# A state-space scan step: the first addition in two pieces, and three side products handed from GpSimd to TensorE and VectorE

## The edit

Five things. VectorE adds `U` in three operations instead of two: the first half's addition is cut at column 256. A new semaphore, `h_pool_done`, releases GpSimd's product after the first of the three. The skip term is no longer made by GpSimd: TensorE adds it into `Y` ahead of a unit's first contraction, by a product with a diagonal matrix. The gate becomes one operation of VectorE that reads `Y`, in the place of the addition of the skip term, and GpSimd's two operations for it go. The second bias becomes a matmul against ones, and GpSimd's operations for it go. The tables of steps are remade, most entries by zero to three steps, some by more.

```diff
             def scan_step(m, t):                       # GpSimd
                 pool.wait_ge(a_ready, exps(T, 0))
-                pool.wait_ge(h_done, H_CREDIT + HALVES * (T - 1) + 1)
+                pool.wait_ge(h_pool_done, T)
 ...
             def scan_step(m, t):                       # VectorE
 ...
                 dve.wait_ge(y_done, T + 1)
+                if T:
+                    dve.wait_ge(v_pool_done, T)
+                dve.wait_ge(u_ready, HALVES * T + 1)
+                cols = slice(0, POOL_COLS)
+                tt(HR[:, t % H_RING, 0, cols], V[:, 0, cols], u_bank(T, 0)[:, cols], ALU.add).then_inc(h_pool_done, 1)
                 for e in range(HALVES):
+                    cols = slice(POOL_COLS if e == 0 else 0, PH * D)
                     dve.wait_ge(v_done, HALVES * T + e + 1)
-                    if e == 0 and T:
-                        dve.wait_ge(v_pool_done, T)
                     dve.wait_ge(u_ready, HALVES * T + e + 1)
-                    tt(HR[:, t % H_RING, e], V[:, e], u_bank(T, e)[:, :], ALU.add).then_inc(h_done, 1)
+                    tt(HR[:, t % H_RING, e, cols], V[:, e, cols], u_bank(T, e)[:, cols], ALU.add).then_inc(h_done, 1)
 ...
-            def y_add(v):                              # VectorE
+            def gate(v):
                 c = back(dve, "dve", v)
                 dve.wait_ge(y_done, Y_CREDIT + unit(v) * TU + (halves(v)[-1] + 1) * Q)
-                c.done(tt(tile(v).YG[:, hs(v)], tiles(Y[:, :])[:, hs(v)], XD[:, unit(v) % GATES, hs(v)], ALU.add))
+                c.done(tt(tile(v).YM[:, hs(v)], tiles(Y[:, :])[:, hs(v)], SZ[:, unit(v) % GATES, hs(v)], ALU.mult))
 ...
             def scan_y(m, t):                          # TensorE
 ...
+                if t == 0:
+                    for h in range(T2):
+                        for k in range(K2):
+                            mm(Y[:, h * D + k * 128:h * D + (k + 1) * 128], XCT[:, k, h * 128:(h + 1) * 128],
+                               DIAG[:, k, :], start=(h == 0 and k == 0), stop=False, skip_group_check=True)
 ...
             def out_mm(h, k0, k1):                     # TensorE
 ...
+                    if k0 == 0:
+                        mm(dst, ONES[:], B2P[:], start=True, stop=False)
                     for k in range(k0, k1):
-                        mm(dst, HH[:, k, h * 128:(h + 1) * 128], W2[:, k, :], start=(k == 0), stop=False)
+                        mm(dst, HH[:, k, h * 128:(h + 1) * 128], W2[:, k, :], start=False, stop=False)
 ...
-            def skip_x(h):                             # GpSimd: gone, with gate(h) and add_b2(h)
-                    last = tt(XD[:, n % GATES, h], PKX[:, h], DPB[:], ALU.mult)
-            def gate(h):
-                    last = tt(YM[:, h], YG[:, h], SZ[:, v % GATES, h], ALU.mult)
-            def add_b2(h):
-                    last = tt(tile(v).H1B[:, h], tile(v).H1[:, h], B2B[:], ALU.add)
```

Some of the remade tables:

```diff
-POOL_LATE = {"w": 14, "xd0": 14, "xd1": 14, "r1_xb0": 14, "r1_xb1": 17, "cl0": 17, "cl1": 17, "lo_xb0": 18,
-             "lo_xb1": 18, "r1_dt": 21, "lo_dt": 25}
-POOL_BACK = {"ymul0": 1, "ymul1": 3, "rs": 9, "h1b0": 9, "h1b1": 11, "permute": 12}
+POOL_LATE = {"w": 16, "r1_xb0": 19, "r1_xb1": 19, "cl0": 19, "cl1": 19, "lo_xb0": 21, "lo_xb1": 23, "r1_dt": 23,
+             "lo_dt": 25}
+POOL_BACK = {"rs": 9, "permute": 12}
-PE_HALF = {"yT": 17, "wo": 19, "hnT": 25, "s": 31}
+PE_HALF = {"yT": 16, "wo": 24, "hnT": 30, "s": 31}
```

More of the change, by code:

```diff
@@ L65 @@
     "dve": ["carry", "cv1", "cv2", "cv3", "wl", "dt"],
-    "pool": ["w", "xd", "r1_xb", "cl", "lo_xb", "r1_dt", "lo_dt"],
+    "pool": ["w", "r1_xb", "cl", "lo_xb", "r1_dt", "lo_dt"],
 }
@@ L70 @@
     "act": ["yT", "hnT"] + [f"hid{c}" for c in range(HC)] + ["gelu"],
-    "dve": ["yadd", "h1", "st", "ag", "ve", "hn", "sm", "qm", "out"],
-    "pool": ["ymul", "rs", "h1b"],
-}
[L81 to L85, removed]
@@ L101 @@
[L101 to L105, removed]
+    "dve": ["gate", "h1", "st", "ag", "ve", "hn", "sm", "qm", "out"],
+    "pool": ["rs"],
+}
+PE_EARLY = {"embT": 22, "h0": 24, "xnT": 31}
+PE_LATE = {"xm0": 0, "xm1": 2, "z0": 5, "z1": 5, "dt0": 7, "dt1": 8, "bt": 9, "bc": 11, "xt": 13}
+PE_BACK = {"yT": 2, "wo0": 5, "wo1": 7, "hnT": 9, "s": 14, "hid0": 15, "hid1": 16, "hid2": 17, "hid3": 18,
+           "hid4": 19, "hid5": 20, "hid6": 20, "hid7": 22, "q": 25, "out1a": 26, "out1b": 27, "out1c": 27,
+           "out1d": 28, "out0a": 28, "out0b": 28, "out0c": 28, "out0d": 29}
@@ new lines @@
+PE_HALF = {"yT": 16, "wo": 24, "hnT": 30, "s": 31}
+ACT_EARLY = {"embT": 24, "h0": 26}
+ACT_LATE = {"xnT": 0, "xm": 3, "cv0": 3, "silu": 7, "dtx": 11, "na": 11, "e": 11, "bc": 13, "xt": 14, "hi_xb": 14,
+            "ln": 15, "mid_xb": 19, "hi_dt": 21, "mid_dt": 23}
+ACT_BACK = {"store": 0, "yT": 3, "hnT": 11, "hid0": 17, "hid1": 17, "hid2": 18, "hid3": 19, "hid4": 20, "hid5": 20,
+            "hid6": 22, "hid7": 24, "gelu": 25}
+ACT_HALF = {"yT": 20, "hnT": 29}
+DVE_EARLY = {"st1": 27, "xa": 28, "st2": 28, "xn": 30}
@@ new lines @@
+DVE_LATE = {"carry": 1, "cv1": 5, "cv2": 6, "cv3": 7, "wl": 18, "dt": 20}
+DVE_BACK = {"gate": 1, "h1": 8, "hn": 9, "columns": 13, "sm": 15, "qm": 28, "out": 31}
+DVE_HALF = {"gate": 17, "h1": 26, "hn": 29, "sm": 31}
+POOL_EARLY = {"gather": 7, "rs1": 29, "hres0": 29, "hres1": 29, "rs2": 30}
+POOL_LATE = {"w": 16, "r1_xb0": 19, "r1_xb1": 19, "cl0": 19, "cl1": 19, "lo_xb0": 21, "lo_xb1": 23, "r1_dt": 23,
+             "lo_dt": 25}
+POOL_BACK = {"rs": 9, "permute": 12}
+POOL_FILL = {"cs1": 10, "cs2": 15, "cs3": 25, "cs0": 28}
@@ L107 @@
+POOL_HALF = {"rs": 29}
+SP_LATE = {"hi": 14, "mid": 14, "lo": 18, "hi_dt": 18, "mid_dt": 21, "lo_dt": 25, "rows0": 26, "decay0": 27,
+           "decay1": 27}
+SP_NEXT = {"rows1": 5}
 LORA_SLOT = 12
@@ L139, in build @@
         ACOL = sb("ACOL", [128, 2])
-        DPB = sb("DPB", [128, D])
+        DIAG = sb("DIAG", [128, K2, 128])
         BDT1 = sb("BDT1", [128, D])
         B1C = sb("B1C", [128, HC])
-        B2B = sb("B2B", [128, D])
+        B2P = sb("B2P", [128, D])
         SCL = sb("SCL", [128, 1])
@@ L180, in build @@
         SZ = sb("SZ", [128, GATES, T2, D])
-        XD = sb("XD", [128, GATES, T2, D])
         RM = sb("RM", [128, PH, Q, D], BF16)
@@ L190, in build @@
         V = sb("V", [128, HALVES, PH * D])
-        YG = sb("YG", [128, T2, D])
         YM = sb("YM", [128, T2, D])
@@ L195, in build @@
         H1 = sb("H1", [128, T2, D])
-        H1B = sb("H1B", [128, T2, D])
         BST = sb("BST", [128, T2, 6])
@@ L209, in build @@
         HH = sb("HH", [128, HC, TOK])
-        QM = YG[:, 0, :]
+        QM = sb("QM", [128, TOK])
         OUT = H1
-        Tile = namedtuple("Tile", "YG YM YT H1 H1B BST BMV BVE BRS HN HNT SM QM")
-        whole_tile = Tile(YG[:], YM[:], YT[:], H1[:], H1B[:], BST[:], BMV[:], BVE[:], BRS[:], HN[:], HNT[:], SM[:], QM)
-        half_tile = Tile(H0[:], XA[:], XNT[:], DEX, DW, ST[:, 0], MV[:, 0], VE[:, 0], RS[:, 0], PKX, XCT[:],
+        Tile = namedtuple("Tile", "YM YT H1 BST BMV BVE BRS HN HNT SM QM")
+        whole_tile = Tile(YM[:], YT[:], H1[:], BST[:], BMV[:], BVE[:], BRS[:], HN[:], HNT[:], SM[:], QM[:])
+        half_tile = Tile(XA[:], XNT[:], DEX, ST[:, 0], MV[:, 0], VE[:, 0], RS[:, 0], PKX, XCT[:],
                          PK[:, XW:XW + TOK], PK[:, XB:XB + TOK])
@@ L244, in build @@
         h_done = sem("h_done")
+        h_pool_done = sem("h_pool_done")
         y_done = sem("y_done")
@@ L382, in build @@
                  (WDTB[:], wdtb), (WC2[:], wc2), (BDT1[:], bdt),
-                 (OWN[:], own), (HALF[:], half), (ACOL[:, 0:1], alog), (DPB[:], row(dp, DPB)), (SEL[:], sel)]
+                 (OWN[:], own), (HALF[:], half), (ACOL[:, 0:1], alog), (DIAG[:], dp), (SEL[:], sel)]
         BACK_WEIGHTS = [(WOUT[:], wout), (W1[:], w1), (W2[:], w2), (B1C[:], b1), (MASKQ[:], maskq),
-                        (B2B[:], row(b2, B2B)), (SCL[:], row(scale, SCL))]
+                        (B2P[:], b2), (SCL[:], row(scale, SCL))]
         block = ctx.enter_context(nc.Block())
@@ L561, in softplus_fix @@
                 return step
-            def skip_x(h):
[L565 to L568, removed]
-                    last = tt(XD[:, n % GATES, h], PKX[:, h], DPB[:], ALU.mult)
-                    if h == T2 - 1:
-                        c.done(last)
-                return step
             def split_mid(all_cols, name, part):
@@ L581, in step @@
                         c.after("act", f"hi_{name}")
-                        if name == "xb":
-                            c.after("pool", "xd")
                     last = tt(PK[:, cols], PK[:, cols], HI[:, cols], ALU.subtract)
@@ L621, in fill_cs @@
                 last.then_inc(cs_filled, 1)
-            def gate(h):
[L625 to L628, removed]
-                    last = tt(YM[:, h], YG[:, h], SZ[:, v % GATES, h], ALU.mult)
-                    if h == T2 - 1:
-                        c.done(last)
-                return step
-            def add_b2(h):
```

(45 more changed lines are left out.)

## The computation

```python
def step(h, inp):                              # 256 steps, one after the other
    dt_t, xc_t, B_t, C_t = inp
    A_bar = jnp.exp(A * dt_t[..., None])
    h = A_bar * h + xc_t[..., None] * B_t[:, None, :]
    y_t = jnp.einsum('bdn,bn->bd', h, C_t) + xc_t * Dp      # skip term: xc_t * Dp
    return (h, y_t)
...
y = jnp.swapaxes(ys, 0, 1) * jax.nn.silu(z)                 # gate
y = jnp.einsum('bsd,ed->bse', y, W_out)
return y + residual
...
h = jax.nn.gelu(h, approximate=False)                       # feed-forward layer
out = jnp.einsum('bsh,oh->bso', h, W2) + scale * jnp.einsum('bsh,boh->bso', h, m2) + b2   # second bias
```

## Where the time went without the edit

| what | value |
| --- | --- |
| time, median of 3 runs | 908.36 us (899.98 to 908.7) |
| profiled execution: its time | 905.26 us |
| its span on the slowest core | 903.4 us |
| VectorE busy | 754.7 us, 84% |
| TensorE matmul busy | 720.5 us, 80% |
| ScalarE busy | 496.0 us, 55% |
| GpSimd busy | 373.9 us, 41% |
| of it the scan products, `V<-AR,HR` 128x256 | 255 operations, 194.1 us |
| of it the skip term, `XD<-PK,DPB` 128x256 | 16 operations, 13.9 us |
| of it the gate, `YM<-YG,SZ` 128x256 | 14 operations, 12.3 us |
| of it the second bias, `H1B<-H,B2B` 128x256 | 14 operations, 11.5 us |
| TensorE, last product, `BA<-W,HH` 128x256 | 240 matmuls, mean 409 ns |
| stretch 400 to 500 us: VectorE, TensorE, GpSimd busy | 92.84, 85.25, 47.02 us |

### One profiled run, no edit

How to read it: one execution, slowest core, us unless ns; L and a number is a source line. 1 busy time by engine, 2 the same in 40 slices (tenths; PEclk the granted TensorE clock), 3 DMA queues, 4 the chain that set the end, 5 groups by cost and what they waited for, 6 DMA issues and landing times. The chain is left out here.

```text
span 903.4 us, 15602 instructions; the slowest of 8 cores (881.7 to 903.4 us)
## 1 busy us (share of the span) xinstructions
PE 720.5 (80%) x5042; PEld 353.0 (39%) x5042; DVE 754.7 (84%) x1324; ACT 496.0 (55%) x833; POOL 373.9 (41%) x473
## 2 busy tenths in 40 slices
PE   1616867887987888787897898897897888789898
PEld 0402411243443444343443453443443443324367
DVE  2135899999999989999989988999989988899851
ACT  1414655456665847466745856465755856345632
POOL 4041364336443554345433653345433552342310
PEclk9856967688999989999989988998989988988998
DMA  7064032500243123401242123301243123400000
GB/s 184 23 134 60 4 79 41 73 4 21 77 64 52 30 59 51 71 4 27 74 66 41 30 60 60 62 5 28 70 60 50 27 59 52 67 3 1 3 12 12
DMA packets 61906, 42.86 MB, mean 47 GB/s; under 512 B 25760, under 2 KB 57600, under 8 KB 60416
## 3 DMA queue, kind: packets, MB, share of 16 engines
q1 hardware_dynamic: 59440, 37.13, 21.8%
q10 hardware_dynamic: 1872, 4.20, 1.6%
q0 software_dynamic: 512, 0.53, 0.3%
HBM read 22.37 MB, written 19.40 MB: 46 GB/s over the span
## 5 line engine op out<-in xcount | busy, mean ns | idle before, releaser
L742 ACT ACTIVATE AR<-DT,ACOL 128x512 f32<-128x512 f32 x510 | 324.0, 690 | 287.2 <-PE DT L1414 286.4
L1147 DVE TENSOR_TENSOR HR<-V,U 128x512 f32<-128x512 f32 x512 | 326.7, 678 | 67.4 <-PE U L1394 52.0
L684 POOL TENSOR_TENSOR V<-AR,HR 128x256 f32<-128x256 f32 x255 | 194.1, 761 | 388.2 <-DVE HR L1147 233.1
L1139 DVE TENSOR_TENSOR V<-AR,HR 128x256 f32<-128x256 f32 x510 | 346.9, 719 | 1.3 <-ACT AR L742 1.1
L1394 PE MATMUL U<-RM,LS 18*128 18x256 bf16 x1024 | 109.3, 294 | 117.1 <-DVE HR L1147 107.2
L1429 PE MATMUL Y<-HR,CS 128*32 128x256 f32 x2048 | 182.0, 431 | 1.5 <-issue 1.5
L1414 PE MATMUL DT<-DTR,SEL 128*128 128x512 bf16 x510 | 171.0, 417 | 4.8 <-DMA DTR<-rows_x 3.0
L1394 PEld LDWEIGHTS U<-RM,LS 18*128 18x128 bf16 x1024 | 29.8, 94 | 220.8 <-DVE HR L1147 154.6
L1414 PEld LDWEIGHTS DT<-DTR,SEL 128*128 128x128 bf16 x510 | 31.6, 99 | 131.3 <-issue 91.0
L1429 PEld LDWEIGHTS Y<-HR,CS 128*32 128x32 f32 x2048 | 42.5, 113 | 63.8 <-issue 63.5
L1365 PE MATMUL BA<-W,HH 128*128 128x256 f32 x240 | 66.5, 409 | 0.0
(11 more groups left out here) (140 smaller groups left out, 742.7 us busy)
## 6 DMA issues: line engine op xcount, KB each, us to landing
RM<-rows_x SPq DMA_DIRECT2D x64, 144.0 KB
LS<-rows_b SPq DMA_DIRECT2D x64, 72.0 KB
rows_x<-HI SPq DMA_DIRECT2D x16, 192.0 KB, 2.3
rows_x<-MID SPq DMA_DIRECT2D x16, 192.0 KB, 2.3
rows_x<-LO SPq DMA_DIRECT2D x16, 192.0 KB, 2.4
DTR<-rows_x SPq DMA_DIRECT2D x96, 32.0 KB, 6.3
W<-in_w ACTq DMA_DIRECT2D x2, 1024.0 KB, 8.0
rows_b<-HI SPq DMA_DIRECT2D x16, 96.0 KB, 2.2
```

Of the source, the lines that this page charges most:

```text
L684: tt(V[:, 0, cols], AR[:, T % A_RING, 0, cols], HR[:, (t - 1) % H_RING, 0, cols], ALU.mult).then_inc(v_pool_done, 1)
L742: return nc.scalar.activation(dst, src, func, **kw)
L1139: tt(V[:, e, cols], AR[:, T % A_RING, e, cols], HR[:, (t - 1) % H_RING, e, cols], ALU.mult).then_inc(v_done, 1)
L1147: tt(HR[:, t % H_RING, e], V[:, e], u_bank(T, e)[:, :], ALU.add).then_inc(h_done, 1)
```

## On the chip

Faster: a run takes 5.5% less time than it did.

| what | before | after |
| --- | --- | --- |
| time, median of 4 runs each | 904.17 us | 853.94 us (852.32 to 855.35) |
| ratio, 95% interval | | 0.9449 (0.9373 to 0.9524) |
| span of the profiled execution | 903.4 us | 850.5 us |
| VectorE busy | 754.7 us | 708.3 us |
| GpSimd busy | 373.9 us | 339.7 us |

The account below looks back on a forecast made before the run. The prediction took VectorE to bound the kernel, busy for 92.84 us between 400 and 500 us. Its terms, 40 + 20 - 16 - 6 = 38 us less, gave 870 us, with 845 to 894 as the range.

Parts of the forecast that it names:

- The overlap with GpSimd's own scan product: VectorE's product pairs: GpSimd's product released after half the first addition saves 0.25 us in about 20 of 32 steps, 40 us.
- All losses to such overlaps: All 255 pairs of VectorE's products: 366.5 us instead of some 258, so about 109 us lost beside GpSimd.
- Two for one cost 0.06 us more a step, 16 us in all: VectorE's third addition: two 256-column operations replace one of 512 columns, costing 0.06 us a step, 16 us in all.
- The hand-over of GpSimd's side products: GpSimd loses 44 side operations: 20 us saved, about 12 from less slowed VectorE products, some 8 from additions' waits.
- TensorE's added matmuls: TensorE gains four small and two 256-column matmuls a unit, 11 us in all; later `U` costs 6 us.
- The rival: TensorE sets a step's pace, freed time becomes waiting for `U`: about 925 us; slower by over 1% had chance 0.08.

## Review

### Why the prediction was right in the main and wrong in some of its terms

The main cause is that GpSimd runs beside VectorE's products much less than before. Each of these products reads two operands from SBUF and is held up while GpSimd computes; in all they took 366.5 us before the change and 316.4 us after it. About half of the gain came from releasing GpSimd's own scan product early: with the cut addition and the early release alone the kernel took 884.08 us, a ratio of 0.9716 (0.9664 to 0.9767). The other half came from taking the three side products away from GpSimd: with that alone it took 882.54 us, a ratio of 0.9697 (0.9658 to 0.9736).

A product of VectorE that starts while GpSimd is at work ends only after GpSimd's operation. In the kernel before, VectorE's timeline and GpSimd's show it at one place:

```profile
446.81 2.22 DVE L1139 TENSOR_TENSOR V<-AR,HR 128x256 f32<-128x256 f32 x2
```

```profile
446.46 0.73 POOL L684 TENSOR_TENSOR V<-AR,HR 128x256 f32<-128x256 f32 x1 [1.65 <-DVE HR L1147]
447.14 1.34 POOL L598 TENSOR_TENSOR LO<-PK,MID 128x512 bf16<-128x512 f32 x1
```

GpSimd's two operations end at 448.48 us and VectorE's pair, 1.01 us when it runs alone, at 449.03 us, 0.55 us later, about the 0.60 us at which 512-column operations follow each other. The additions, with one operand in PSUM, take no notice. Durations of all 512 of them in the kernel before (minimum, median, maximum in ns), and under them those of the products:

```profile
L1147 DVE TENSOR_TENSOR HR<-V,U x512: 671/675/690, 73.5 to 874.3; 128x512 f32<-128x512 f32 x171
```

```profile
L1139 DVE TENSOR_TENSOR V<-AR,HR x510: 405/677/1644, 75.9 to 873.1; 128x256 f32<-128x256 f32 x85, 128x512 f32<-128x512 f32 x85
```

The Trainium skill, SBUF — State Buffer, section Who interferes with whom, says that a VectorE instruction with two SBUF inputs contends with a GpSimd instruction that reads SBUF, and that one with at most one SBUF input does not (outside modes with two ports). The traces agree: additions within 671 to 690 ns, products from 405 to 1,644 ns.

The forecast was 870 us, a gain of 38 us; the change gave 853.94 us against 904.17 us. Point by point:

- **The overlap with GpSimd's own scan product was put at 40 us, from 0.25 us in 20 of 32 steps of each unit.** Right as VectorE's time, too high as the kernel's. Compared with a kernel that has the cut addition but the late release, the early release took 39.6 us off the products (367.3 to 327.7 us; the 256-column one 602 to 461 ns). The kernel went from 906.92 to 884.08 us, by their ratios (1.0014 and 0.9716) some 27 us. Part of what VectorE saved came back as waiting for TensorE's `U`, which rose from 40.3 to 60.9 us. The step took each microsecond saved on VectorE for one of the kernel.
- **All losses to such overlaps were put at 109 us**, by holding 366.5 us against pairs of 1.01 us. That mixes two ways of counting: in the 366.5 us the two products of a pair, which overlap, are counted separately, in the 1.01 us they are counted once. With both counted once the products took 346.9 us, so some 89 us were lost. The sum of the forecast did not use this figure. The kernel before:

```profile
L1139 DVE TENSOR_TENSOR V<-AR,HR 128x256 f32<-128x256 f32 x510 | 346.9, 719 | 1.3 <-ACT AR L742 1.1
```

- **"Two for one cost 0.06 us more a step, 16 us in all".** This step failed. The 16 us are there as busy time: with the cut alone VectorE was busy for 16.8 us longer. They are not there as time: that kernel took 906.92 us, a ratio of 1.0014 (0.9971 to 1.0058). Waits in front of the additions fell by 14.6 us of the 16.8, the one for TensorE's `U` from 52.0 to 40.3 us. That is the slowest core; over all eight cores the mean span rose by 7.7 us, so the cut is not free on each of them. The forecast charged the added work as if VectorE never waited, though it had the 67.4 us of such waits at hand. For release and cut together it came to 24 us, and 26 us were measured: that this fits is luck, for two terms were too high and of opposite sign.
- **The hand-over of GpSimd's side products was put at 20 us: 12 from slower products, 8 from late ones.** The mechanism was right, the size too small. With the hand-over alone the products took 13.8 us less (366.5 less 352.7) and the waits for GpSimd's late product fell by 11.8 us (14.9 to 3.1). The kernel took 882.54 us, some 28 us less with TensorE's new matmuls already paid, where the forecast had 20 less 6: most of what it fell short by lies here. That GpSimd's time is the reason, and not the shorter chain from gate to output projection, was shown by putting idle operations of the same size back on GpSimd, whose results nobody reads, with cut, release and hand-over in place and the tables of before: the time rose from 856.07 to 882.12 us, the ratio from 0.9447 to 0.9768.
- **TensorE's added matmuls were put at 11 us busy, and 6 us of time through a later `U`.** Busy time was about twice that, 10.9 + 9.5 + 0.7 = 21.1 us for the diagonal products and the bias products, in TensorE's groups of the kernel after:

```profile
L1388 PE MATMUL Y<-DIAG,XCT 128*128 128x128 f32 x64 | 10.9, 324 | 1.3 <-DVE YM L1023 1.3
...
L1323 PE MATMUL BA<-B2P,ONES 128*128 128x256 f32 x30 | 9.5, 399 | 0.0
...
L1323 PE MATMUL FB<-B2P,ONES 128*128 128x256 f32 x2 | 0.7, 431 | 0.9 <-ACT HH L702 0.9
```

  Each of these products counts as two matmuls in the trace (64 for 32, 32 for 16); the forecast counted six a unit. Their price in time is not settled. The kernel with cut, release, hand-over and idle GpSimd operations differs from the one with cut and release alone mainly by these matmuls and the gate in one operation: 0.9768 (0.9683 to 0.9854) against 0.9716 (0.9664 to 0.9767), about 5 us more, with intervals that overlap. The wait for `U`, 52.0 us before and 56.7 us after, does not show it, as cut and release move that wait by more.
- **The rival, that TensorE sets the pace and the time rises to about 925 us**, did not come. TensorE has room: its matmuls fill 88.12 us of the stretch from 400 to 500 us after, 85.25 before, and VectorE still fills more, 95.73 us. Its mechanism is there in part: some 21 us of what the early release freed turned into waiting for `U`.
- **The remade tables** were given no term, and with the rest of the change none can be measured: 856.07 us with the tables of before, 853.94 us with the new ones, ratios 0.9447 and 0.9449, each to within about 1%. With the addition whole, however, the new tables took 868.09 us and the old ones 882.54 us, with waits for `U` of 44.2 instead of 58.1 us. Why the cut takes that gain away wasn't tried.
- **TensorE's clock** was given no term either, and it rose: the mean granted clock of the profiled core was 0.886 before and 0.930 after. Cores with a mean between 0.915 and 0.925 can be compared: their median span was 885.5 us before, 869.8 us with cut and release alone, 872.8 us with the hand-over alone, and 854.0 us with both, under the tables of before. So at an equal clock some 31 us are there of the 43 us by which the mean span of all cores fell (895.3 to 852.2), and the rest goes with the rise. The idle GpSimd operations lowered the mean of all cores from 0.927 to 0.910, so the clock seems to be in part a result of what GpSimd does to the steps; at the equal clock they still cost some 24 us (878.2 us). How much the higher clock gives by itself no run separates.

Early release and hand-over carry about half of the gain each. Their ratios multiply to 0.9422, and both together, with the tables of before, measured 0.9447.

### What to carry to other kernels

Before cutting or moving work between VectorE and GpSimd, look at where their operations meet in the timeline. In this kernel GpSimd beside a VectorE operation with two SBUF operands held it up, and beside one with an operand in PSUM cost it nothing, so GpSimd's product was best released where VectorE's PSUM work begins. Time added to or saved on the busiest engine is not yet time of the kernel: 16.8 us more of it cost the slowest core nothing, and 39.6 us less gave some 27 us, as the waits in front of the same engine changed the other way. So set a price against these waits, and where they are of one size, run that part alone. And judge a hand-over by what it frees on the engine that gives the work away, which can be tested by putting idle work back.

### What the runs showed of the hardware that was not expected

- Behind a GpSimd operation VectorE's product does not begin afresh. Counted from GpSimd's end at 448.48 us, 0.55 us are left of the 512-column product, where the same product alone takes about 0.68 us. That the start of the operation had passed while it was held up is a reading of these two numbers.
- GpSimd is slowed too, not VectorE alone: the gate products took 876 ns and the skip products 885 ns on average in the kernel before, against 727 ns for the residual's additions of the same size; GpSimd's scan product at 479.07 us, beside VectorE's products, took 1.17 us instead of 0.73.
- TensorE's granted clock rose though no part of the change was meant for it: between 500 and 600 us it was 0.91 before and 1.00, the 2.4 GHz level throughout, after. Before, TensorE's `U` matmuls sat idle behind VectorE's additions for 107.2 us, after for 67.7 us. Which of the two comes first no run shows.
